# Two stacked cross-attentions on one core: key halves of 512 and 238 columns, and an order of steps for each kind of item

## The diff under test

The keys of a group are projected as columns 0 to 511 and 512 to 749, in place of 0 to 375 and 376 to 749. The three table rows per group become eight, one for each kind of item: item 0, item 1, items 2 to 6, 7, 8, 9, 10 to 15, and the tail; the orders in them were made for the even halves. Each engine keeps the same steps; their places move. The store of a result waits for each half of the rows by itself.

```diff
+PHASES = [0, 1, 2, 2, 2, 2, 2, 3, 4, 5, 6, 6, 6, 6, 6, 6, 7]
 PE_STEPS = table(
# group 0 of the items between: before one row, now one for item 1, items 2-6, 7, 8, 9, 10-15
-    "X0 V0 M1 X1 Y9 X2 S0 Y10 V1 Y11 X3 S1 Y0 X4 Y1 X5 S2 K0 S3 K1 M0 Y2 Y3 X6 X7 S4 Y4 Q T0 X8 Y5 Y6 X9 S5 T1 V2 S6 X10 Y7 X11 Y8 S7",
+    "X0 V0 M1 X1 Y9 V1 S0 X2 Y10 Y11 X3 S1 K0 S2 X4 Y0 X5 Y1 S3 Y2 X6 K1 M0 X7 Y3 Y4 S4 Q S5 X8 Y5 V2 Y6 S6 X9 X10 Y7 Y8 S7 X11",
+    "X0 V0 M1 X1 Y9 X2 Y10 Y11 S0 X3 V1 X4 S1 Y0 Y1 Y2 S2 K0 S3 X5 K1 X6 M0 Q Y3 X7 S4 T0 Y4 X8 Y5 S5 V2 X9 X10 Y6 S6 Y7 X11 T1 Y8 S7",
...
-    K_HALVES = [(0, SPAN), (SPAN, SKV)]
+    PIECE = 512
+    K_HALVES = [(0, PIECE), (PIECE, SKV)]
...
-            return g + UNITS * (1 - self.first + self.tail)
+            return g + UNITS * PHASES[self.lo]
...
             def store_result(it, count):
-                sp.wait_ge(out_ready, count)
                 dst = out[it.i - 2 - B] if it.lo > B + 1 else x1[it.i - 2]
                 for t in range(2):
+                    sp.wait_ge(out_ready, count - 1 + t)
                     sp.dma_start(dst[t * QH:(t + 1) * QH, :], y_sb[0:QH, t, :]).then_inc(out_stored, 16)
```

More of the change, by code:

```diff
@@ L123, in cross_attention_stack @@
     VCOLS = 2 * DK + 1
-    PIECE = 512
     SUMS = GROUP * SQ // QH
```

## The program it belongs to

```python
# x (8, 224, 512), ctx (8, 750, 512); 16 heads of 32
Q, K, V = x @ Wq.T + bq, ctx @ Wk.T + bk, ctx @ Wv.T + bv      # split into heads
attn = softmax(Q @ K.T / sqrt(32))
y = (attn @ V) @ Wo.T + bo + x
x = layernorm(y) * gamma + beta
```

## Where the time went without the edit

| | before |
|---|---|
| profiled execution, its own time | 1497.14 us |
| its span | 1495.4 us |
| PE busy | 1441.6 us, 96% |
| ACT, POOL, DVE busy | 1074.5, 1053.5, 973.5 us |
| PE idle ahead of L663 (products with the values), of it for POOL e_lo | 9.5, 8.4 us |
| PE idle ahead of L626 (scores), of it for DVE row_max | 9.9, 6.5 us |
| PE idle ahead of L545 (projections), of it for the first weights (DVE w_lo) | 9.3, 6.7 us |

### Its profile

One profiled execution on the slowest core, in us unless ns is written; L12 is line 12 of the kernel. 1 busy time (PEld: TensorE's weight loads), 2 busy tenths in 40 slices (PEclk: granted clock), 3 DMA queues, 4 the chain that ended last, 5 costly groups with the idle time before them and its releaser, 6 DMA issues.

```text
span 1495.4 us, 31387 instructions
## 1 busy us (share of the span) xinstructions
PE 1441.6 (96%) x10944; PEld 1378.8 (92%) x10944; DVE 973.5 (65%) x1457; ACT 1074.5 (72%) x2354; POOL 1053.5 (70%) x936
## 2 busy tenths in 40 slices
PE   6999999999999999999999999999999999999995
PEld 5899999999999999999999999999999999999983
DVE  4466666767657576676866657666676757657564
ACT  3577777777767777777777777777777777777763
POOL 2477776768677676777767768677777767777663
PEclk9799999999999999999999999999999999999997
DMA  6557646655656646657557566556557457555532
GB/s 181 100 120 124 151 101 119 141 94 139 119 119 128 109 115 121 146 128 154 111 128 156 128 137 134 92 135 110 127 105 132 102 98 156 99 117 132 103 64 56
DMA packets 141323, 180.65 MB, mean 121 GB/s; under 512 B 43240, under 2 KB 96616, under 8 KB 141168
## 3 DMA queue, kind: packets, MB, share of 16 engines
q1 hardware_dynamic: 141168, 178.64, 57.9%
HBM read 56.64 MB, written 11.24 MB: 45 GB/s over the span
## 4 chain that ended last, share of the span: by engine, by line
PE 39%; DMA 4%; SPq 3%; ACT 2%; DVE 1%; issue 1%; POOL 1%; DVEq 0%; POOLq 0%; ACTq 0%
PE proj L545 7%; PE proj L547 7%; PE proj L546 7%; PE sc L648 5%; PE pv L663 5%; PE pv L664 4%; DMA q_stack<-stage_hi 3%; PE sc L626 3%; PE sc L627 2%; SPq L455 2%; SPq L457 1%; POOL e_lo L998 1%; DMA sums<-pv_sb 1%; ACT e_hi L793 1%; ACT e_ring L796 1%
## 5 line engine op out<-in xcount | busy, mean ns | idle before, releaser
L998 POOL TENSOR_TENSOR e_lo<-e_ring,e_hi 125x448 fp32r<-125x448 f32 x756 | 902.6, 1211 | 345.7 <-ACT e_ring L796 276.5
L865 DVE TENSOR_REDUCE row_max<-sc 112x1 fp32r<-112x752 f32 x512 | 479.8, 937 | 359.0 <-PE sc L627 357.3
L793 ACT ACTIVATE e_hi<-sc 125x448 fp32r<-125x448 f32 x768 | 420.9, 548 | 151.9 <-PE pv L664 92.0
L796 ACT ACTIVATE e_ring<-sc 125x448 f32<-125x448 f32 x768 | 424.3, 552 | 1.0 <-DVE e_lo L919 1.0
L663 PE MATMUL pv<-e_hi,v_sb 125*65 125x224 f32 x1536 | 352.4, 267 | 9.5 <-POOL e_lo L998 8.4
L664 PE MATMUL pv<-e_lo,v_sb 125*65 125x224 f32 x1536 | 350.3, 266 | 0.0
L648 PE MATMUL sc<-q_stack,k_stack 128*125 128x224 f32 x1536 | 281.5, 277 | 1.1 <-ACT e_ring L796 0.5
L648 PEld LDWEIGHTS sc<-q_stack,k_stack 128*125 128x125 f32 x1536 | 233.5, 188 | 7.1 <-ACT e_ring L796 4.6
L545 PE MATMUL proj<-w_hi,c_hi 128*125 128x256 f32 x768 | 222.1, 289 | 9.3 <-DVE w_lo L855 6.7
L663 PEld LDWEIGHTS pv<-e_hi,v_sb 125*65 125x65 f32 x1536 | 210.1, 137 | 16.3 <-issue 13.8
L547 PE MATMUL proj<-w_lo,c_hi 128*125 128x256 f32 x768 | 217.5, 283 | 0.0
(11 more groups left out here) (80 smaller groups left out, 2200.7 us busy)
## 6 DMA issues: line engine op xcount, KB each, us to landing
k_stack<-stage_hi SPq DMA_DIRECT2D x256, 187.5 KB, 4.4
k_stack<-stage_lo SPq DMA_DIRECT2D x128, 187.5 KB, 4.9
raw<-in_ctx_t SPq DMA_DIRECT2D x62, 375.0 KB, 4.1
q_stack<-stage_hi SPq DMA_DIRECT2D x256, 56.0 KB, 4.3
pv_wide<-pv_sb SPq DMA_DIRECT2D x128, 112.0 KB, 2.6
raw<-in_w_pieces SPq DMA_DIRECT2D x28, 256.0 KB, 3.1
q_stack<-stage_lo SPq DMA_DIRECT2D x128, 56.0 KB, 4.1
pv_wide<-inverse SPq DMA_DIRECT2D x64, 112.0 KB, 2.5
```

Of the source, the lines that this page charges most:

```text
L793: nc.scalar.activation(e_hi[:, c % 4, :], src, ACT.Exp, scale=SCALE).then_inc(e_hi_act, 1)
L796: nc.scalar.activation(e_ring[0:KEYS, c % 3, :], src, ACT.Exp, scale=SCALE).then_inc(exp_done, 1)
L865: nc.vector.tensor_reduce(row_max[0:QH, j // 2, qt, j % 2:j % 2 + 1], sc[0:QH, 0:2, 0:SPAN], AX.XY, ALU.max).then_inc(max_done, 1)
L998: nc.gpsimd.tensor_tensor(e_lo[:, c % 4, :], e_ring[0:KEYS, c % 3, :], f32(e_hi[:, c % 4, :]), ALU.subtract).then_inc(e_lo_pool, 1)
```

## Expected

TensorE was taken to bound the kernel. Split +2, orders -6, mismatch with even-halves orders +1 and separate final store waits -0.5 summed to -3.5 us, about 1495 us; predicted 1495.5 us, range 1488 to 1503.

## On the chip

The kernel now needs 0.83% more time.

The kernel became slower: 1511.03 us median of 4 runs (1509.86 to 1513.07) against 1499.2 us of 4 (1497.03 to 1501.63), ratio 1.0083 (95% interval 1.0068 to 1.0099), about 12 us.

A forecast was written before the change was run, and what follows sets the result against it.

The forecast's parts named there:

- TensorE bounds the kernel: Between 60 and 1420 us TensorE is busy 1343.85 of 1360 us; only its columns or 16.15 us of gaps move time.
- The split priced at +2 us: Key projections on TensorE: 512 and 238 columns cost +1 to +5 us over 64 groups of 12 pairs; +2 taken.
- The orders priced at -6 us: TensorE's 16.15 us of gaps: orders per kind of item close 6 us, mostly from 610 to 880 and in first items.
- the charge of 1 us for orders made for even halves: First key half holds TensorE 0.7 us longer, is evacuated later; uncovered waits cost 1 us more than buffer slack hides.
- the strongest way to a slower kernel: Columns cost +5 us, mismatched orders +6 us over 64 groups, ending at 1504 us; slower by over 0.2%: chance 0.25.
- gains between 610 and 880 us: TensorE's gaps there, 6.65 us in 270 us, were where the new orders should mostly gain, besides the first items.

## Looking back

### Why the prediction was wrong

**The main cause.** The loss is neither in the split nor in the new orders but in the two together. With the new orders and the halves put back to 376 and 374 the kernel ran at 0.9977 of the time before; with the old orders and the split alone at 0.9974; with both at 1.0083. In the new orders the split thus costs 1.0083 - 0.9977 = 1.06%, about 16 us. TensorE writing 512 and 238 columns, while ScalarE and VectorE still took out 376 and 374, gave 1.0055, so most of it is TensorE's work shifted in time (how much exactly stays rough: the ratios are of different sets of runs); TensorE writing 376 and 374 columns while 512 and 238 were taken out gave 0.9980, no loss.

**How it happens,** in one group (item 4, group 2) of the changed kernel. Timeline of start and duration; L894 is an exponential, L880 and L985 take the first key half out, L966 is a row maximum, L737 the turn of the maxima (the TensorE step M0, which needs the last row maximum):

```profile
412.91 0.40 PE L646 MATMUL proj<-c_hi,w_hi 128*128 128x512 f32 x1
...
417.17 0.55 ACT L894 ACTIVATE e_hi<-sc 125x448 fp32r<-125x448 f32 x1 [2.62 <-PE pv L765]
418.04 0.55 ACT L894 ACTIVATE e_hi<-sc 125x448 fp32r<-125x448 f32 x1
418.88 0.71 ACT L880 ACTIVATE stage_hi<-proj,cols 128x512 fp32r<-128x512 f32 x1
419.63 0.75 DVE L985 SCALAR_TENSOR_TENSOR stage_lo<-proj,cols,stage_hi 128x512 fp32r<-128x512 f32 x1 [0.50 <-ACT stage_hi L880]
420.30 0.93 DVE L966 TENSOR_REDUCE row_max<-sc 112x1 fp32r<-112x752 f32 x1
421.28 0.27 PE L737 MATMUL sc<-ident,row_max 112*2 112x112 f32 x2 [0.47 <-DVE row_max L966]
```

The same steps with the new orders and even halves:

```profile
410.69 0.34 PE L646 MATMUL proj<-c_hi,w_hi 128*128 128x376 f32 x1
...
414.20 0.54 ACT L894 ACTIVATE e_hi<-sc 125x448 fp32r<-125x448 f32 x1 [1.89 <-PE pv L765]
415.07 0.55 ACT L894 ACTIVATE e_hi<-sc 125x448 fp32r<-125x448 f32 x1
415.92 0.60 ACT L880 ACTIVATE stage_hi<-proj,cols 128x376 fp32r<-128x376 f32 x1
416.55 0.61 DVE L985 SCALAR_TENSOR_TENSOR stage_lo<-proj,cols,stage_hi 128x376 fp32r<-128x376 f32 x1 [0.38 <-ACT stage_hi L880]
417.34 0.94 DVE L966 TENSOR_REDUCE row_max<-sc 112x1 fp32r<-112x752 f32 x1 [0.18 <-PE sc L728]
418.39 0.27 PE L737 MATMUL sc<-ident,row_max 112*2 112x112 f32 x2
```

Count from the first matmul of the first key half. With 512 columns that half holds TensorE 0.7 us longer, so the steps behind it (scores, shifted scores, products), and the exponentials that need them, come 0.75 us later (4.26 against 3.51 us). The new order of ScalarE takes the first half out behind both pairs of exponentials: at 5.97 against 5.23. VectorE takes its low part and only then the last row maximum: at 7.39, released by VectorE's own queue, where it was released by TensorE's scores at 6.65. The second half, 0.7 us shorter, brings TensorE to the turn hardly later (its last matmul ahead of it starts at 7.64 against 7.60); so it waits and starts it at 8.37 instead of 7.70. The row shows 0.47 us of idle time of these 0.67, because the matmul ahead of it is recorded longer than the distance at which matmuls follow each other.

**How much of the loss this is.** Between 60 and 1420 us TensorE's gaps were 16.42 us with the new orders and even halves and 25.53 in the changed kernel: 9.1 of the 16 us show as idle time, mostly at the turn (in the whole execution from 4.6 to 11.8 us, 19 times for 7) and ahead of projections whose bank is not yet taken out (stage_lo, from 4.6 to 8.3 us). Part of the rest is delay that the rows understate, as above; it was not accounted for to the end. The longest wait, 3.52 us ahead of a turn in item 9, has another link. ScalarE had taken the first half out by 874.86 us, but VectorE's order has the reciprocal of the sums ahead of the low part, and that one waited for a DMA:

```profile
874.17 0.69 ACT L880 ACTIVATE stage_hi<-proj,cols 128x512 fp32r<-128x512 f32 x1
876.61 0.20 DVE L996 RECIPROCAL sums<-sums 112x8 f32<-112x8 f32 x1 [2.73 <-DMA sums<-pv_sb]
877.74 0.74 DVE L985 SCALAR_TENSOR_TENSOR stage_lo<-proj,cols,stage_hi 128x512 fp32r<-128x512 f32 x1
879.38 0.35 PE L737 MATMUL sc<-ident,row_max 112*2 112x112 f32 x2 [3.52 <-DVE row_max L966]
```

With even halves the same turn waited too, 1.30 us, so 2.2 of the 7.2 us that the turn's waits grew are this one place.

Behind this idle stretch TensorE ran for a while at the lower of its two clock levels, 1.2 GHz, a granted 0.50 (its stretch: us, PE busy, granted clock, DMA share, GB/s):

```profile
878.50:885.30 6.80, 5.92 (x29) 0.50 0.27 72
```

Between 60 and 1420 us a matmul starts every 0.13 us in the mean (1360 us, 10221 matmuls), by which these 29 would have taken about 3.9 us in place of 6.8: as an estimate, the stretch cost this execution 3 us. It does not explain the loss: with the queries put ahead of the turn the kernel took 1.0112 of the time before, and its trace shows no such stretch between 60 and 1420 us.

**Why the old orders took the split well.** This part is read from traces and was not tested alone. The old order of ScalarE takes the first half out one pair of exponentials earlier in such a group. Over the whole kernel before, its evacuation waited mostly for a DMA that empties the staging buffer, not for TensorE; in the changed kernel mostly for TensorE. The groups of ScalarE's first-half evacuations (busy, mean ns, idle before and its releasers), before, and after:

```profile
L779 ACT ACTIVATE stage_hi<-proj,cols 128x376 fp32r<-128x376 f32 x64 | 36.9, 577 | 41.3 <-DMA q_stack<-stage_hi 37.2 <-PE proj L547 3.9
```

```profile
L880 ACT ACTIVATE stage_hi<-proj,cols 128x512 fp32r<-128x512 f32 x64 | 44.6, 696 | 51.8 <-PE proj L648 37.4 <-DMA q_stack<-stage_hi 14.5
```

Both parts of the change move it. With the new orders and even halves the idle time stood at 24.7 us for TensorE and 20.3 for the DMA, with the old orders and the split at 18.7 and 31.9. The likely reading: where the DMA sets the evacuation, a longer first half fills that wait; where the first half itself sets it, every added column is a delay. What is measured is that the old orders with the split cut TensorE's gaps between 60 and 1420 us from 16.15 to 11.04 us, the turn's wait from 4.4 to 1.0 us among them; why, stays open.

**Point by point.**
- That TensorE bounds the kernel and only gaps or columns can move it: right as far as the traces go. TensorE's gaps between 60 and 1420 us grew by 9.4 us against the kernel before, its own columns cost at most 3.
- The split priced at +2 us on TensorE, from 0.343 to 0.349 us a pair against 0.342: right in size, eleven pairs took 3.80 against 3.76 us, which over 64 groups of 12 pairs is 3 us at most. But the split alone, under the old orders, took about 4 us off the kernel; the sum had no term for that.
- The orders priced at -6 us: the sign was right, the size too large. The new orders alone, with the new store, gained 0.23%, about 3.5 us.
- The step that failed is the charge of 1 us for orders made for even halves, on the ground that the buffers of the scores and of the exponentials give slack. Under the new orders the split cost 16 us where the sum had 3 (2 for the columns, 1 for the mismatch), and at most 3 of the 16 are columns, so this term was about 13 us or more. In the group shown, the chain that runs late (evacuation of the first half, last row maximum, turn) passes through no such buffer: each link waits in the queue of its engine behind the one before.
- What it named as the strongest way to a slower kernel was this mismatch, with 0.1 us of new gap in each of 64 groups; the measured cost is about 0.2 to 0.25 us a group (13 to 16 us over 64), and not spread evenly: the turn waited 19 times in all. With the 0.7 us shift in hand, a group should have been walked through on ScalarE's and VectorE's rows: what stands behind the first half there, and what TensorE has to do until it needs the result.
- The prediction looked for gains between 610 and 880 us. The new orders with even halves did cut the gaps there, from 6.65 to 4.67 us. In the changed kernel they stood at 7.23 us, nearly half of it the 3.52 us wait in item 9.

### What to carry to other kernels

A static order of steps and the sizes of the steps are one object: a size that costs nothing by itself (here 0.04 us in 11 pairs of matmuls) can turn a gain of 0.2% into a loss of 0.8% when the order was laid out for another. Under the old orders the same size gained 0.26%. Before shifting work from one piece to the next, ask what is released by the end of the first piece and what the second one was covering; if something else sets that release, such as a DMA, a longer first piece may be free (the likely reading here, not tested alone), and if the piece itself does, it is a delay. Moving a wait along TensorE's queue need not shorten the chain behind it: with the turn put behind 1.3 us of matmuls its wait fell by 11.1 us and the kernel took 1.0112 of the time before, no less than the changed kernel's 1.0083.

### What the runs showed of the hardware

A VectorE instruction with two full operands in SBUF took far longer while GpSimd ran: the centring of 112 x 512 values has a median of 0.75 us, took 2.48 us at one place in the changed kernel, where GpSimd ran an x_lo and an e_lo instruction and then paused, and 4.69 us in the new orders with the short half first (columns 0 to 237, then 238 to 749). There GpSimd ran one x_lo and three e_lo instructions from 378.82 to 383.11 us with no pause; VectorE's started at 378.97 and ended at 383.66, 0.55 us behind the last of them. With the later end the last row maximum and the turn came later too, and the turn waited 2.34 us in each of four items. With even halves this instruction also took up to 2.49 us in the faster run, so it is not what slowed the changed kernel.

The Trainium skill says in "SBUF — State Buffer", section "Who interferes with whom", that a VectorE instruction with two SBUF inputs contends with a GpSimd instruction that reads SBUF, and that the port pair the two engines share is an exclusive lock. The traces agree, and show in addition that VectorE's instruction ended only behind four of GpSimd's in a row, not behind the first.
